# Pooling over four row buffers with sums by halving, and row attention's products over 128 partitions

## The chip, the core and the metric

The kernel is one program on one core of a Trainium2 chip. Its engines are PE (TensorE, matrix products), DVE (VectorE), ACT (ScalarE), POOL (GpSimd) and SP (which issues transfers); they run side by side, each in its own order, and wait for each other at semaphores. The metric is the device time of one execution in microseconds (us). Before the change the median of three runs is 10563.5 us (10551.47 to 10582.28).

## The reference, cut to what matters

The input `x` is 32 rows of 2048 steps of 64 features. Three blocks follow: pooling of every four steps by a softmax, attention over the rows, and a product-key feed-forward block with causal attention. The change lies in the first two.

```python
def tok(x, W):                                  # x [32, 2048, 64] -> [32, 512, 64]
    xr = x.reshape(32, 512, 4, 64)
    att = softmax(xr @ W, axis=-2)              # over the four steps of a group, per feature
    return sum(xr * att, axis=-2)

def attn(x, Wq, bq, Wk, bk, Wv, bv):            # x [R=32, C=512, E=64], 8 heads of 8
    q, k, v = heads(x @ Wq.T + bq), ...         # each [H=8, C=512, R*8=256]
    q = softmax(q, axis=-1) * 256 ** 0.5        # over the 256 features of a column and head
    k = softmax(k, axis=-2)                     # over a head axis of 8 in the layout used
    context = einsum('bhnd,bhne->bhde', k, v)
    out = einsum('bhnd,bhde->hbne', q, context)
    return back_to(out, [R, C, E])

h = tok(x, W)
h = h + attn(layernorm(h), ...)
h = h + ffn(layernorm(h), ...)                  # untouched by the change
```

In `attn` the reference moves the axes so that the softmax of the keys and the sum of `context` run over the 8 heads and the sums over `d` and `e` run over 32 rows times 8 features. The kernel takes the 512 columns in four blocks of 128 and in each block two halves of 64 columns, called `f`; a sum over one half and the 8 heads gives one context.

## The kernel before, in words

**Stage A, pooling** (lines L410, L551, L628, L636, L1011, L1016, L1286 to L1310). A loop over the 32 rows, two rows to a turn (`u` = 0, 1), in two buffers `raw`. For each row SP loads 512 KB (L410) as 128 partitions by 1024 elements; it waits for `a_raw_free`, which DVE raises once the sum over that buffer's weighted values is done (L1307). PE transposes the row in 8 pieces (L628), ACT copies them out of PSUM (L1011), PE multiplies by a block-diagonal `w_tok2` (L636), DVE takes the largest of four (L1292) and subtracts it (L1294), ACT takes exponentials (L1016), POOL multiplies them by the row (L551), and DVE sums exponentials (L1302) and weighted values (L1307) over the four steps, with a reciprocal (L1304) between and a product (L1310) behind. DVE does L1292 and L1294 for both rows of a turn, then the sums for both. The sums are reductions whose innermost step is 64 elements apart.

**Stage B, row attention** (L643 to L716, L1020 to L1040, L1317 to L1396). A loop of four turns, one for each block of 128 columns. DVE centres and scales 32 rows (L1320 to L1335). Then eight groups of four rows: PE transposes four pieces of 64 columns into 64 partitions (L652), ACT copies (L1027), PE multiplies by the 64x192 matrix of queries, keys and values (L662), DVE adds the bias and lays the result out by heads in `qkv` (L1343). PE's order within a group is transposes, a wait for ACT's copy, products; the next group's transposes come behind them. After the groups DVE finds the largest keys (L1352) and queries (L1355), PE turns and spreads the maxima, and ACT takes the exponentials of queries (L1030) and keys (L1033). PE then makes the contexts: for each half `f` and each half `m` of the features, 8 products over that half's 64 partitions (L687, 256 columns), and 8 more by a column of ones (L692) that give the keys' sums. PE transposes the queries (L701), ACT copies them (L1038), PE multiplies by the scaled contexts (L714) and DVE adds the pooled values (L1394).

**Stage C** is the layer norm behind both (from 908 us), and then the main loop over the 32 rows, from about 1090 us to the end. No line of it is changed.

No planner sets the order: it is written out by hand in each engine's block, and `nc.Fori` repeats it.

Of the kernel before, what the change touches and what calls it, by code (L numbers as in the profile page):

```python
# [12 lines left out]
ACT = mybir.ActivationFunctionType  # L13
AX = mybir.AxisListType

P = 128
R, N, E, POOL = 32, 512, 64, 4
H = 8
# [109 lines left out]
def build(nc, x, keysvals, tables, w_tok, w_qkv, b_qkv, wqpk_t, pk_t, w_q, w_o, kept, kept_ln, split_i, split_j, rsums, out):  # L128
    ctx = ExitStack()
    with ctx:  # L130
# [24 lines left out]
        raw = work[:, 0:2048].rearrange("x (u c) -> x u c", u=2)  # L155
# [17 lines left out]
        qkv = work[:, 7296:13440].rearrange("x (t h r d) -> x t h r d", t=3, h=H, r=R)  # L173
# [62 lines left out]
        wqkv_s = sb("wqkv_s", [E, 3 * E])  # L236
# [16 lines left out]
        MISC, SIM, U, ACC, PT, O = 0, 1, 2, 4, 6, 7  # L253

# [9 lines left out]
        a_raw_in = [sem(f"a_raw_in{u}") for u in range(2)]  # L264
# [20 lines left out]
        b_kshift = sem("b_kshift")  # L285
        b_kexp = sem("b_kexp")
# [108 lines left out]
        def _(sp):  # L395
# [4 lines left out]
            sp.dma_start(wqkv_s[:], w_qkv).then_inc(weights_in, 16)  # L400
# [6 lines left out]
            with sp.Fori(0, R // 2) as r2:  # L407
                for u in range(2):
                    sp.wait_ge(a_raw_free, r2 * 2 + (u + 1))
                    sp.dma_start(raw[:, u].rearrange("x (b c) -> x b c", b=NB),  # L410
                                 x[r2 * 2 + u, :, :].rearrange("(b p q) f -> p b (q f)", b=NB, p=P)
                                 ).then_inc(a_raw_in[u], 16)
# [90 lines left out]
        def _(pool):  # L503
            nc.gpsimd.memset(w_tok2[:], 0.0).then_inc(const_made, 1)
# [42 lines left out]
            with pool.Fori(0, R // 2) as r2:  # L547
                for u in range(2):
                    pool.wait_ge(a_exp, r2 * 2 + (u + 1))
# [60 lines left out]
        def _(pe):  # L610
            pe.wait_ge(const_made, 13)
            pe.wait_ge(weights_in, 16 * 8)
# [10 lines left out]
            with pe.Fori(0, R // 2) as r2:  # L623
                for u in range(2):
                    pe.wait_ge(a_raw_in[u], r2 * 16 + 16)
                    pe.nop(nofuse=True)
                    for j in range(8):
                        last = nc.tensor.transpose(ps[:, 4 * u + j // 4, (j % 4) * P:(j % 4 + 1) * P],  # L628
                                                   raw[:, u, j * P:(j + 1) * P], ident[:])
                    last.then_inc(a_t_ps, 1)  # L630
                    pe.wait_ge(a_t_sb, r2 * 2 + (u + 1))
# [1171 lines left out]
```

## Time and profile before

| what | value |
|---|---|
| median of the runs, us | 10563.5 |
| the profiled execution: its time, its span, us | 10593.97, 10592.1 |
| stage A, from the first load of a row to the last product of DVE, us | 13.09 to 402.74 |
| stage B, four turns, us | 402.74 to 908.08 |
| layer norm, lists and loads ahead of the main loop, us | 908.08 to about 1090 |
| main loop, us | about 1090 to 10592.1 |
| busy over the whole span: PE, DVE, ACT, POOL | 86%, 81%, 65%, 68% |
| busy in stage A: PE, DVE, ACT, POOL | 146.89, 261.02, 67.85, 74.97 us of 389.65 |
| busy in stage B: PE, DVE, ACT, POOL | 341.53, 172.23, 60.49, 0.00 us of 505.34 |
| granted PE clock as a share of 2.4 GHz, A, B, main loop | 0.66, 0.54, 0.94 |

How to read it: the shares over the whole span are those of the main loop, which is nine tenths of the time. The stages that the change touches have other limits, so they are read from their own stretches. The engines' busy times there are far below the length of the stage, so the stages are chains of waits, and the question is which engine works while the others wait.

### The profile page before, as it was taken

What the parts mean: (1) busy time and instruction counts of PE and PEld (TensorE: products, weight loads), DVE (VectorE), ACT (ScalarE), POOL (GpSimd) and SP (SyncE); (2) the same over time, 40 slices, a digit from 0 to 9 for tenths busy, and PEclk for the clock granted to TensorE, in tenths of its full rate; (3) what the DMA queues carried; (4) which work ended last, traced back from release to release, by engine and by line L of the source; (5) the groups of instructions that cost most, each with busy time, mean ns of one, the idle gap of its engine ahead of it and who ended that gap; (6) DMA issues with size and microseconds to landing.
All of it is one profiled execution on the core that took longest, in us unless ns stands there. A gap on an engine that the chain in (4) does not pass through costs nothing.

```text
span 10592.1 us, 172780 instructions
## 1 busy us (share of the span) xinstructions
PE 9074.5 (86%) x31892; PEld 4642.3 (44%) x31892; DVE 8596.6 (81%) x31218; ACT 6894.2 (65%) x16950; POOL 7231.4 (68%) x6271
## 2 busy tenths in 40 slices
PE   3563799999999999999999999999999999998499
PEld 3452344444444444444444444444444444444245
DVE  6536888888888888888888888888888888888573
ACT  1111677777777777777777777777777777776375
POOL 2102677777777777777777777777777777776673
PEclk6555899999999999999999999999999999999797
DMA  1001555555555555555555555555555555554352
GB/s 46 20 0 44 132 129 128 127 125 131 129 128 127 126 131 130 120 130 126 128 126 126 128 131 126 131 127 124 127 128 127 126 128 124 133 129 113 84 128 61
DMA packets 759321, 1213.67 MB, mean 115 GB/s; under 512 B 154608, under 2 KB 556208, under 8 KB 758160
## 3 DMA queue, kind: packets, MB, share of 16 engines
q1 hardware_dynamic: 531856, 781.31, 31.1%
q0 software_dynamic: 198656, 407.24, 16.2%
q10 hardware_dynamic: 27648, 12.60, 0.7%
q8 instruction: 367, 6.01, 0.3%
q14 instruction: 794, 6.50, 0.2%
HBM read 1124.78 MB, written 75.83 MB: 113 GB/s over the span
## 4 chain that ended last, share of the span: by engine, by line
PE 34%; DVE 24%; POOL 15%; issue 11%; DVEq 9%; ACT 4%; DMA 2%; ACTq 0%; POOLq 0%; SPq 0%
POOL arena L588 14%; PE ps L809 14%; DVE arena L1603 5%; PE ps L853 4%; PE ps L791 4%; DVE arena L1437 2%; PE ps L878 2%; DVEq L1539 2%; DVE onehot L1532 2%; DVE arena L1584 2%; PE ps L866 2%; DVE onehot L1541 2%; DMA arena<-keysvals,rows 1%; DVE arena L1586 1%; DVE neg_max L1688 1%
## 5 line engine op out<-in xcount | busy, mean ns | idle before, releaser
L588 POOL DMA_INDIRECT arena<-keysvals,rows x6144 | 7072.0, 1151 | 2264.3 <-issue 2039.3
L809 PE MATMUL ps<-arena,table 128*128 128x512 f32 x10240 | 5473.9, 616 | 20.3 <-DVE arena L1603 8.8
L1109 ACT ACTIVATE arena<-ps 128x512 f32<-128x512 f32 x5120 | 3082.2, 603 | 1573.7 <-PE ps L791 1535.8
L1603 DVE SCALAR_TENSOR_TENSOR arena<-arena 128x1024 f32<-128x1024 f32 x2560 | 3114.1, 1218 | 293.4 <-ACT arena L1109 278.5
L1120 ACT ACTIVATE arena<-arena,weight 128x128 f32<-128x128 f32 x6144 | 2707.7, 504 | 510.4 <-DMA arena<-keysvals,rows 401.6
L809 PEld LDWEIGHTS ps<-arena,table 128*128 128x128 f32 x10240 | 2020.0, 198 | 1171.6 <-issue 995.2
L791 PE MATMUL ps<-cells,pick 120*128 120x512 bf16 x5120 | 2020.0, 395 | 389.4 <-ACT arena L1109 364.9
L791 PEld LDWEIGHTS ps<-cells,pick 120*128 120x128 bf16 x5120 | 568.8, 111 | 1276.2 <-issue 1260.6
L853 PE MATMUL ps<-arena 64*128 64x128 f32 (+3 forms) x2048 | 893.0, 519 | 209.4 <-ACT arena L1154 205.9
L878 PEld LDWEIGHTS ps<-arena 128*128 128x128 f32 x5120 | 770.3, 201 | 521.7 <-issue 521.7
L1688 DVE TENSOR_REDUCE neg_max<-ps 128x1 f32<-128x128 f32 (+3 forms) x1024 | 497.3, 486 | 494.5 <-PE ps L855 489.1
L1154 ACT ACTIVATE arena<-ps,neg_max 128x128 f32<-128x128 f32 (+3 forms) x1024 | 526.3, 514 | 385.4 <-DVE neg_max L1688 340.1
L853 PEld LDWEIGHTS ps<-arena 64*128 64x128 f32 x2048 | 325.8, 199 | 1001.5 <-issue 999.7
L878 PE MATMUL ps<-arena 128*128 128x64 f32 x5120 | 716.4, 273 | 0.0
L1584 DVE TENSOR_REDUCE arena<-arena 128x64 f32<-128x1024 f32 x384 | 465.7, 1213 | 51.5 <-ACT arena L1120 51.4
L866 PE MATMUL ps<-ident,arena 128*128 128x128 f32 x2560 | 489.8, 292 | 0.0
L1164 ACT COPY arena<-ps 128x128 f32<-128x128 f32 (+3 forms) x1024 | 465.8, 455 | 1.3 <-PE ps L866 1.3
L1586 DVE TENSOR_REDUCE arena<-arena 128x64 f32<-128x1024 f32 x384 | 463.9, 1208 | 0.0
L1532 DVE TENSOR_TENSOR onehot<-onehot 128x448 f16<-128x448 f16 (+2 forms) x1164 | 343.6, 295 | 101.1 <-issue 5.0
L1437 DVE MATCH_REPLACE8 arena<-top,arena 128x64 f32<-128x64 f32 x2056 | 402.6, 208 | 0.0
L556 POOL TENSOR_TENSOR arena<-arena 128x2048 f32<-128x2048 f32 x4 | 14.4, 3617 | 539.4 <-DVE arena L1416 539.4
L1083 ACT COPY code_wide<-codes 128x864 f16<-128x864 f16 x384 | 354.3, 923 | 18.7 <-DVE onehot L1541 17.5
(205 smaller groups left out, 8754.9 us busy)
## 6 DMA issues: line engine op xcount, KB each, us to landing
table<-tables SPq DMA_DIRECT2D x640, 512.0 KB
cells<-split_i SPq DMA_DIRECT2D x320, 768.0 KB
arena<-keysvals,rows POOLq DMA_INDIRECT x6144
cells<-split_j SPq DMA_DIRECT2D x960, 64.0 KB
rsum_wide<-rsums SPq DMA_DIRECT2D x160, 256.0 KB
split_i<-parts SPq DMA_DIRECT2D x320, 96.0 KB
split_j<-parts SPq DMA_DIRECT2D x160, 192.0 KB
arena<-x SPq DMA_DIRECT2D x32, 512.0 KB, 3.8
```

The costliest lines, as they stand in the source:

```text
L588: pool.indirect_dma_start(gathered[:, n % SLOTS, s, :], None, keysvals[:, :], bass.IndirectOffsetOnAxis(ap=rows[:, k.odd, b, at:at + 1], a ...
L791: nc.tensor.matmul(ps[:, U + c % 2, :], pick[:, at % 2].rearrange("x j i -> x (j i)"), cells[:, half, at // 2, :], start=True, stop=True). ...
L809: nc.tensor.matmul(ps[:, bank, :], table[:, n % 2, c % PIECE, :], ring[:, c // SEL % RING, c % SEL, :], start=(c % CH == 0), stop=(c % CH ...
L853: nc.tensor.matmul(ps[:, SIM, 0:w], qt[half, h // 2, b * P:w], kt[half, k.odd, h // 2, 0:w], start=True, stop=False)
L866: last = nc.tensor.transpose(ps[:, PT, j * P:(j + 1) * P], probs[:, s % 2, j * P:(j + 1) * P], ident[:])
L878: last = nc.tensor.matmul(ps[:, O, h * E:(h + 1) * E], probs_t[:, s % 2, j * P:(j + 1) * P], vv[:, k.odd, j, h, :], start=(j == 0), stop=( ...
L1109: nc.scalar.activation(ring[:, c // SEL % RING, c % SEL, :], ps[:, U + c % 2, :], ACT.Exp).then_inc(c_expo, 1)
L1120: last = nc.scalar.mul(weighed[:, :, s], gathered[:, n % SLOTS, s, :], weight[:, k.odd, b, g, s:s + 1])
L1437: nc.vector.match_replace(out=left[(slice(None),) + at], imm_value=LOWEST, in_to_replace=largest[(slice(None),) + at][:, 0:8], in_values=v ...
L1584: red(kk[:, b, g + 1, :], src, AX.X, ALU.add)
L1603: nc.vector.scalar_tensor_tensor(out=e, in0=e, scalar=1.0, in1=e, op0=ALU.is_ge, op1=ALU.mult, accum_out=dense_sum[:, m:m + 1]).then_inc(c ...
L1688: red(neg_max[:, s % 4:s % 4 + 1], ps[:, SIM, 0:(b + 1) * P], AX.X, ALU.max, negate=True).then_inc(c_max, 1)
```

## The change

In stage A the row buffers become four, at four places in `arena`; the loops take four rows to a turn, in two pairs. The two reductions over four steps become two elementwise additions each: steps 0 and 1 plus steps 2 and 3 (128x512 elements) into a new place, then its halves (128x256). In stage B each group's four rows are transposed in two pieces of 128 columns, so that two rows lie one above the other in 128 partitions, and are multiplied by `wqkv2`, which holds the 64x192 matrix twice, block-diagonally, with zeros beside; PE's order puts the next group's transposes ahead of a group's products. The exponentials of the keys are written by half into two tiles `k_alone`, whose other half POOL sets to zero in each turn, so that the context products run over 128 partitions; the values get a tile of their own with a 257th column of ones, so that the sum of the keys is one column of the same product and the separate products by ones go. POOL also clears `wqkv2` at the start.

```diff
-        raw = work[:, 0:2048].rearrange("x (u c) -> x u c", u=2)
+        raw = [work[:, at:at + 1024] for at in (0, 1024, 12288, 13312)]
+        places = work[:, 14336:15360].rearrange("x (u c) -> x u c", u=2)
...
-        qkv = work[:, 7296:13440].rearrange("x (t h r d) -> x t h r d", t=3, h=H, r=R)
+        qkv = work[:, 7264:11360].rearrange("x (t h r d) -> x t h r d", t=2, h=H, r=R)
+        vals = work[:, 11360:13416].rearrange("x (h c) -> x h c", h=H)
+        k_alone = [work[:, at:at + 2048].rearrange("x (h c) -> x h c", h=H) for at in (4864, 13440)]
...
-        wqkv_s = sb("wqkv_s", [E, 3 * E])
+        wqkv2 = sb("wqkv2", [P, 2, 3 * E])
...
+        CONTEXT = [[0, 1], [2, 7]]
...
-            sp.dma_start(wqkv_s[:], w_qkv).then_inc(weights_in, 16)
+            sp.dma_start(wqkv2[0:E, 0], w_qkv).then_inc(weights_in, 16)
+            sp.dma_start(wqkv2[E:P, 1], w_qkv).then_inc(weights_in, 16)
...
-            with sp.Fori(0, R // 2) as r2:
-                for u in range(2):
-                    sp.wait_ge(a_raw_free, r2 * 2 + (u + 1))
+            with sp.Fori(0, R // 4) as r4:
+                for u in range(4):
+                    sp.wait_ge(a_raw_free, r4 * 4 + (u + 1))
...
+            nc.gpsimd.memset(wqkv2[:], 0.0)
...
-                    nc.gpsimd.tensor_tensor(weighted[:, u], expd[:, u], raw[:, u], ALU.mult
+                    nc.gpsimd.tensor_tensor(weighted[:, u % 2], expd[:, u % 2], raw[u], ALU.mult
...
+            with pool.Fori(0, NB) as cb:
+                pool.wait_ge(b_t_ps, cb * 8 + 8)
+                pool.nop(nofuse=True)
+                nc.gpsimd.memset(k_alone[0][E:P], 0.0)
+                nc.gpsimd.memset(k_alone[1][0:E], 0.0).then_inc(b_kzero, 1)
...
-                for g in range(8):
-                    if g >= 2:
-                        pe.wait_ge(b_t_sb, cb * 8 + (g - 1))
+                for g in range(9):
+                    if g < 8:
+                        if g >= 2:
+                            pe.wait_ge(b_t_sb, cb * 8 + (g - 1))
+                            pe.nop(nofuse=True)
+                        for i in range(2):
+                            last = nc.tensor.transpose(ps[:, g % 2, i * P:(i + 1) * P],
+                                                       normed[:, 4 * g + 2 * i:4 * g + 2 * i + 2, :]
+                                                       .rearrange("x r e -> x (r e)"), ident[:])
+                        last.then_inc(b_t_ps, 1)
+                    if g > 0:
+                        pe.wait_ge(b_t_sb, cb * 8 + g)
                         pe.nop(nofuse=True)
...
+                        if g >= 3:
+                            pe.wait_ge(b_qkv_sb, cb * 8 + (g - 2))
+                            pe.nop(nofuse=True)
+                        for i in range(2):
+                            last = nc.tensor.matmul(ps[:, 2 + 2 * ((g - 1) % 2) + i, 0:384],
+                                                    norm_t[:, (g - 1) % 2, i * P:(i + 1) * P],
+                                                    wqkv2[:].rearrange("x i c -> x (i c)"),
+                                                    start=True, stop=True)
+                        last.then_inc(b_qkv_ps, 1)
...
+                pe.wait_ge(b_kzero, cb + 1)
...
                 for f in range(2):
-                    half = slice(f * E, (f + 1) * E)
                     for m in range(2):
                         for h in range(H):
-                            keys = qkv[half, 1, h, 16 * m:16 * (m + 1), :].rearrange("x r d -> x (r d)")
-                            nc.tensor.matmul(ps[:, f, m * 256:(m + 1) * 256], keys,
-                                             qkv[half, 2, h].rearrange("x r d -> x (r d)"),
-                                             start=(h == 0), stop=(h == H - 1))
-                        for h in range(H):
-                            keys = qkv[half, 1, h, 16 * m:16 * (m + 1), :].rearrange("x r d -> x (r d)")
-                            last = nc.tensor.matmul(ps[:, [2, 7][f], m:m + 1], keys, ones[half, 0:1],
+                            last = nc.tensor.matmul(ps[:, CONTEXT[f][m], 0:257],
+                                                    k_alone[f][:, h, m * P:(m + 1) * P], vals[:, h, :],
                                                     start=(h == 0), stop=(h == H - 1))
...
-                    nc.scalar.copy(norm_t[0:E, g % 2, :], ps[0:E, g % 2, :]).then_inc(b_t_sb, 1)
+                    nc.scalar.copy(norm_t[:, g % 2, 0:2 * P], ps[:, g % 2, 0:2 * P]).then_inc(b_t_sb, 1)
...
-                nc.scalar.activation(qkv[:, 1], qkv[:, 1], ACT.Exp).then_inc(b_kexp, 1)
+                for f in range(2):
+                    half = slice(f * E, (f + 1) * E)
+                    last = nc.scalar.activation(k_alone[f][half], qkv[half, 1].rearrange("x h r d -> x h (r d)"),
+                                                ACT.Exp)
+                last.then_inc(b_kexp, 1)
...
-            drain().then_inc(a_raw_free, 2)
+            drain().then_inc(a_raw_free, 4)
...
+            def add_up_places(out_, of, u):
+                of = of.rearrange("x (b q g) -> x b q g", b=NB, q=POOL)
+                two_sums = places[:, u].rearrange("x (b q g) -> x b q g", b=NB, q=2)
+                tt(two_sums, of[:, :, 0:2], of[:, :, 2:4], ALU.add)
+                drain()
+                return tt(out_, two_sums[:, :, 0], two_sums[:, :, 1], ALU.add)
...
-                    red(gden, expd[:, u].rearrange("x (b q g) -> x b g q", b=NB, q=POOL), AX.X, ALU.add)
+                        add_up_places(gden, expd[:, u], u)
...
-                    red(gnum, weighted[:, u].rearrange("x (b q g) -> x b g q", b=NB, q=POOL), AX.X, ALU.add
-                        ).then_inc(a_raw_free, 1)
+                        add_up_places(gnum, weighted[:, u], u).then_inc(a_raw_free, 1)
```

Three places show the order of the instructions. The first is PE in stage B, the groups of queries, keys and values (L652 and L662 before, L667 and L678 now; `normed` lies in `arena`). Before, a group's transposes and its products alternate:

```order
L652 MATMUL ps<-ident,arena 64x128 x4
L655 ISA
L662 MATMUL ps<-wqkv_s,arena 128x192 x4
L652 MATMUL ps<-ident,arena 64x128 x4
L655 REGISTER_ALU
L662 MATMUL ps<-wqkv_s,arena 128x192 x4
```

Now:

```order
L667 MATMUL ps<-ident,arena 128x128 x4
L672 ISA
L678 MATMUL ps<-wqkv,arena 128x384 x2
L667 MATMUL ps<-ident,arena 128x128 x2
L672 REGISTER_ALU
L678 MATMUL ps<-wqkv,arena 128x384 x2
```

The first four transposes belong to two groups; from there on each group's transposes stand ahead of the products of the group before it, and eight products of 192 columns in two groups have become four of 384.

The second place is DVE in stage A, the sums of one row. Before (L1302 the exponentials, L1307 the weighted values):

```order
L1302 TENSOR_REDUCE arena<-arena 128x256
L1304 RECIPROCAL arena<-arena 128x256
L1307 TENSOR_REDUCE arena<-arena 128x256
L1310 ISA
L1310 TENSOR_TENSOR arena<-arena 128x256
```

Now (L1308 and L1310 are the two lines of `add_up_places`):

```order
L1308 TENSOR_TENSOR arena<-arena 128x512
L1310 TENSOR_TENSOR arena<-arena 128x256
L1331 RECIPROCAL arena<-arena 128x256
L1308 TENSOR_TENSOR arena<-arena 128x512
L1310 TENSOR_TENSOR arena<-arena 128x256
L1336 ISA
L1336 TENSOR_TENSOR arena<-arena 128x256
```

Each reduction has become two additions at the same place in the order, and nothing else in the row's work has moved.

The third place is PE in stage B, the contexts between the spreading of the maxima (L676 before, L694 now) and the transposes of the queries (L701, L715). Before:

```order
L676 MATMUL ps<-arena,ones 64x128 x4
L687 MATMUL ps<-arena 128x256 x8
L692 MATMUL ps<-ones,arena 128x1 x8
L687 MATMUL ps<-arena 128x256 x8
L692 MATMUL ps<-ones,arena 128x1 x8
...
L701 MATMUL ps<-ident,arena 128x128 x16
```

Now:

```order
L694 MATMUL ps<-arena,ones 64x128 x4
L705 MATMUL ps<-arena 128x257 x32
L715 MATMUL ps<-ident,arena 128x128 x16
```

The 32 products by a column of ones between the 32 context products are gone. (The trace shows each of these products as two instructions, a transpose as one.)

## Rows read from the trace of the kernel before

**Rows 1.** Stretches, stages A, B, main loop: length, busy PE/PEld/DVE/ACT/POOL, PE clock, DMA.

```profile
13.09:402.74 389.65, 146.89 (x768) 134.87 (x768) 261.02 (x192) 67.85 (x67) 74.97 (x32) 0.66 0.15 43
402.74:908.08 505.34, 341.53 (x1128) 277.07 (x1128) 172.23 (x316) 60.49 (x68) 0.00 (x0) 0.54 0.00 0
1090.00:10592.10 9502.10, 8557.47 (x29928) 4222.24 (x29927) 8019.74 (x29973) 6726.71 (x16757) 7084.84 (x6160) 0.94 0.53 124
```

**Rows 2.** Chain of waits in one turn of stage A: start us, us, what.

```profile
204.89 3.81 DMA arena<-x
...
208.83 1.95 PE ps L628 x8
...
212.13 3.77 PE ps L636 x16
...
218.62 2.04 PE ps L636 x16
...
228.78 3.67 DMA arena<-x
```

**Rows 3.** Timeline, DVE and POOL, same turn: start, us, engine, line, what.

```profile
217.28 1.23 DVE L1294 TENSOR_TENSOR arena<-ps,arena 128x1024 f32<-128x1024 f32 x1
...
219.80 2.34 POOL L551 TENSOR_TENSOR arena<-arena 128x1024 f32<-128x1024 f32 x1 [16.80 <-ACT arena L1016]
220.75 1.22 DVE L1292 TENSOR_REDUCE arena<-ps 128x256 f32<-128x1024 f32 x1 [2.24 <-PE ps L636]
222.04 1.23 DVE L1294 TENSOR_TENSOR arena<-ps,arena 128x1024 f32<-128x1024 f32 x1
223.18 1.91 DVE L1302 TENSOR_REDUCE arena<-arena 128x256 f32<-128x1024 f32 x1
...
226.83 1.78 DVE L1307 TENSOR_REDUCE arena<-arena 128x256 f32<-128x1024 f32 x1
228.81 0.42 DVE L1310 TENSOR_TENSOR arena<-arena 128x256 f32 x1 [0.20 <-issue]
229.16 1.88 DVE L1302 TENSOR_REDUCE arena<-arena 128x256 f32<-128x1024 f32 x1
```

**Rows 4.** Groups of instructions, 395 to 920 us: busy us, mean ns, idle before.

```profile
L1363 DVE TENSOR_TENSOR arena<-ident,arena 128x512 f32<-128x512 f32 x4 | 2.8, 692 | 0.3
```

**Rows 5.** Timeline of the layer norm behind stage B.

```profile
910.57 0.18 DVE L1403 TENSOR_SCALAR arena<-arena 128x32 f32<-128x32 f32 x1
...
927.99 3.62 POOL L556 TENSOR_TENSOR arena<-arena 128x2048 f32<-128x2048 f32 x1 [533.85 <-DVE arena L1416]
930.13 1.51 DVE L1403 TENSOR_SCALAR arena<-arena 128x32 f32<-128x32 f32 x1
```

**Rows 6.** Timeline of stage B's second turn, first and last of its groups.

```profile
543.57 1.03 PE L652 MATMUL ps<-ident,arena 128*64 128x128 f32 x4 [17.38 <-DVE arena L1335]
...
545.41 2.90 PE L662 MATMUL ps<-wqkv_s,arena 64*128 64x192 f32 x8 [0.81 <-ACT arena L1027]
...
581.96 1.28 DVE L1343 TENSOR_TENSOR arena<-ps,bqkv_s 128x128 f32<-128x128 f32 x6 [3.53 <-PE ps L662]
```

**Rows 7.** Timeline of the same turn, exponentials of the keys to the outputs.

```profile
596.34 1.91 ACT L1033 ACTIVATE arena<-arena 128x2048 f32<-128x2048 f32 x1 [1.58 <-DVE arena L1367]
...
598.39 7.16 PE L687 MATMUL ps<-arena 64*128 64x256 f32 x16 [4.54 <-ACT arena L1033]
...
638.59 3.67 PE L701 MATMUL ps<-ident,arena 128*128 128x128 f32 x16
...
643.92 8.60 PE L714 MATMUL ps<-arena 128*128 128x256 f32 x32 [1.66 <-ACT arena L1038]
```

**Rows 8.** Stretches of the same turn, columns as in rows 1.

```profile
598.40:638.60 40.20, 40.20 (x129) 34.29 (x129) 2.54 (x3) 0.00 (x0) 0.00 (x0) 0.50 0.00 0
...
646.00:648.00 2.00, 2.00 (x8) 1.69 (x8) 0.00 (x0) 0.00 (x0) 0.00 (x0) 0.78 0.00 0
```

**Rows 9.** Groups of instructions, 0 to 400 us, columns as in rows 4.

```profile
L516 POOL MEMSET w_side<- 10x1024 f32 x1 | 0.9, 944 | 0.1
```

More of the change, by code:

```diff
@@ L262, in build @@
         done_b = sem("done_b")
-        a_raw_in = [sem(f"a_raw_in{u}") for u in range(2)]
+        a_raw_in = [sem(f"a_raw_in{u}") for u in range(4)]
         a_raw_free = sem("a_raw_free")
@@ L285, in build @@
         b_kshift = sem("b_kshift")
+        b_kzero = sem("b_kzero")
         b_kexp = sem("b_kexp")
@@ L1004, in _ @@
             nc.scalar.copy(w_pair[0:E, :, 1, :], by_head[:, 1, 0:D]).then_inc(side_sb, 1)
-            with act.Fori(0, R // 2) as r2:
-                for u in range(2):
-                    act.wait_ge(a_t_ps, r2 * 2 + (u + 1))
-                    act.nop(nofuse=True)
-                    nc.scalar.copy(raw_t[:, u], ps[:, 4 * u:4 * u + 2, :].rearrange("x s c -> x (s c)")
-                                   ).then_inc(a_t_sb, 1)
-                for u in range(2):
-                    act.wait_ge(a_shifted, r2 * 2 + (u + 3))
-                    act.nop(nofuse=True)
-                    nc.scalar.activation(expd[:, u], shifted[:, u], ACT.Exp).then_inc(a_exp, 1)
+            with act.Fori(0, R // 4) as r4:
+                for two in range(2):
+                    for u in range(2):
+                        act.wait_ge(a_t_ps, r4 * 4 + (2 * two + u + 1))
+                        act.nop(nofuse=True)
+                        nc.scalar.copy(raw_t[:, u], ps[:, 4 * u:4 * u + 2, :].rearrange("x s c -> x (s c)")
+                                       ).then_inc(a_t_sb, 1)
+                    for u in range(2):
+                        act.wait_ge(a_shifted, r4 * 4 + (2 * two + u + 3))
+                        act.nop(nofuse=True)
+                        nc.scalar.activation(expd[:, u], shifted[:, u], ACT.Exp).then_inc(a_exp, 1)
             act.wait_ge(done_a, 1)
@@ L1311, in _ @@
             drain().then_inc(done_a, 1)
+            nc.vector.memset(vals[:, :, 256:257], 1.0)
             def wide(v, shape, axis):
@@ L1342, in _ @@
                             r0 = 4 * g + 2 * s
-                            last = tt(qkv[:, t, :, r0:r0 + 2, :].rearrange("x h r d -> x r h d"),
+                            dst = (qkv[:, t, :, r0:r0 + 2, :] if t < 2 else
+                                   vals[:, :, r0 * HD:(r0 + 2) * HD].rearrange("x h (r d) -> x h r d", r=2))
+                            last = tt(dst.rearrange("x h r d -> x r h d"),
                                       ps[:, bank + s, 0:384].rearrange("x (i t h d) -> x i t h d", i=2, t=3, h=H)
@@ L1380, in _ @@
                 for f in range(2):
-                    nc.vector.reciprocal(k_rsum[:, 2 * f:2 * f + 2], ps[:, [2, 7][f], 0:2])
+                    for m in range(2):
+                        nc.vector.reciprocal(k_rsum[:, 2 * f + m:2 * f + m + 1], ps[:, CONTEXT[f][m], 256:257])
                 drain()
@@ L1384, in _ @@
                     for m in range(2):
-                        last = ts(context[:, f, m, :], ps[:, f, m * 256:(m + 1) * 256],
+                        last = ts(context[:, f, m, :], ps[:, CONTEXT[f][m], 0:256],
                                   k_rsum[:, 2 * f + m:2 * f + m + 1], float(R * HD) ** 0.5, ALU.mult, ALU.mult)
```

95 lines of the change are left out of this document (42 added, 53 removed).

## The prediction

> **What bounds the kernel now.** I read the stretches by stage first: the change touches 389.7 us of stage A and 505.3 us of stage B, and what it saves there comes off the end one for one, since the 9502 us of the main loop start only when both are done [rows 1]. In neither stage is an engine full (DVE 261.0 of 389.7 us, PE 341.5 of 505.3), so next I read who waits for whom.
>
> The chain of one turn of stage A begins and ends with a load: the next row is issued when DVE has done L1307 on the buffer, takes 3.81 us, and then come transposes, copy, products, DVE and so on, in a ring. One turn is 228.78 - 204.89 = 23.9 us, and there are 16 [rows 2]. In it DVE has a stretch without a gap, the sums: 229.16 - 223.18 = 5.98 us for a row. L1302 is 1.91 us of it, L1307 1.78; from L1292 to the next L1302 are 2.43 us, the price of a row's maxima and differences [rows 3]. So DVE needs 2 x (5.98 + 2.43) = 16.8 of 23.9 us; the rest is the load and PE's start behind it.
>
> In stage B the timeline of one turn has two long stretches. The eight groups go from 543.57 to 581.96 + 1.28 = 583.24: 39.7 us, with PE waiting for each copy [rows 6]. The contexts go from 598.39 to 638.59: 40.2 us, of which PE is busy in all [rows 7, 8]. The striking row is the clock: 0.50 of 2.4 GHz, that is 1.2 GHz, through 40.2 us without a gap, with products over 64 partitions. The transposes of the queries, over 128, start at 638.59, and between 646 and 648 the mean clock is 0.78: it rose at 648 - 2 x (0.78 - 0.50) / 0.50 = 646.9, 8.3 us after them [rows 7, 8]. So I take it that products over 64 partitions hold the lower level and products over 128 raise it about 8 us after they begin.
>
> The Trainium skill bears on that row (TensorE: Matmul & The Clock Gate, Part 1: The HAM clock gate): it has the gate follow how busy the engine has lately been, and a busy one at 2.4 GHz. This trace disagrees for half the partitions: fully busy, and 0.50 [rows 8].
>
> **Stage A, part by part.** Four buffers: the load is no longer in the ring, since a row is asked for two turns ahead and lands in about 3.8 us [rows 2]. The wait of 12 us before the transposes goes, and what is late next is DVE, or the ring through PE.
>
> Sums by halving: an addition of 128x512 f32 is 0.692 us [rows 4], one of 128x256 is 0.42, like L1310 [rows 3]. With the 0.07 us between two instructions of which one waits for the other (221.97 to 222.04 [rows 3]), 0.69 + 0.07 + 0.42 = 1.18 stands in the place of L1302's 1.91 and of L1307's 1.78. A row's sums become 5.98 - 0.73 - 0.60 = 4.65, and DVE needs 2 x (4.65 + 2.43) = 14.2 us a turn. The ring through PE that remains is DVE 2.43, the exponential 1.29 (from L1294's end at 218.51 to POOL's start at 219.80 [rows 3]), the copy 1.35 (210.78 to 212.13), products 3.77, transposes 1.95, copy 1.35, products 2.04 [rows 2]: 14.2 us too, 15.9 if both sets of products run at 3.77. So with nothing else a turn is about 14.2.
>
> But POOL's multiplication, 2.34 us twice a turn, reads SBUF, and each of the new additions has two operands in SBUF; the reductions had one. Trace of before: L1403, a DVE instruction in SBUF that takes 0.18 us alone, takes 1.51 beside POOL's L556 and ends at 931.64, with POOL at 931.61 [rows 5]. Against that, L1294, with one operand in PSUM, began beside POOL's L551 and took its usual 1.23 [rows 3]. Additions with both operands in SBUF beside POOL the trace does not show: they stall by 0, as L1294, or until POOL ends, as L1403. I take L1403, whose operands are in SBUF too. POOL's first multiplication starts 1.29 us after the first row's L1294 and lasts to 3.63; DVE reaches its first addition 2.43 us after that L1294 and stands 1.2 us. POOL's second one is ready by then and slips in between two additions: 2.3 more. A turn is 14.2 + 3.5 = 17.7 us, so stage A gives 16 x (23.9 - 17.7) = 99 us. Without the stall it would give 16 x 9.7 = 155.
>
> The Trainium skill speaks against the additions here (SBUF — State Buffer, Who interferes with whom): a DVE instruction with two SBUF inputs contends with a GpSimd instruction that reads SBUF, a reduction does not. L1403's row shows such a hold for another kind of instruction, and no row shows it for this one; by that rule the turn is the one with the stall, without it the one of 14.2 us.
>
> **Stage B, part by part.** Groups: PE streams the same columns (8 x 192 = 4 x 384), so a group's products are still about 2.6 us at the lower clock [rows 6]; two transposes of 128x128 are 2 x 1.95 / 8 = 0.49 [rows 2]. Since the next transposes stand ahead of the products, ACT's copy lies beside them, and PE goes on at 3.1 us a group, or 1.6 at the upper clock (products of stage A: 3.77 and 2.04 at either [rows 2]). DVE's six additions, 1.28 us [rows 6], fit in 1.6. With 8 us at the lower clock, 1.1 of it the first transposes and copy: (8 - 1.1) / 3.1 = 2.2 groups; the other 5.8 take 9.3; DVE's last ones 1.8. Together 19.1 against 39.7: -20.6.
>
> Keys: two exponentials of 64x2048 in place of one of 128x2048. The price goes by elements in a partition, 1.91 us each, or half of that if it went by all; I take the first: +1.9, on the path, as PE starts when L1033 ends [rows 7]. POOL's zeros: 944 ns for 1024 elements [rows 9], so 1.9 us twice; they start with the last transposes, 15 us before PE needs them: nothing.
>
> Contexts: 64 instructions of 257 columns, and the products by ones go. At the lower clock one is 7.16 / 16 = 0.45 us [rows 7], at the upper half of that, 0.22. 8 us are 18 instructions, the other 46 take 10.1: 18.1 against 40.2, -22.1. The clock stays up or falls while ACT copies the queries; L714's 8.60 us become 7.0 or stay [rows 7]: -0.8, the middle. DVE's two more reciprocals lie beside ACT's copies. A turn: -20.6 + 1.9 - 22.1 - 0.8 = -41.6; four turns: -166 us.
>
> Start: one more clearing (384 elements, some 0.4 us by rows 9) stands ahead of POOL's other constants, for which PE waits: +0.4. The second load of the weights is issued while those are made.
>
> **Sum.** -99 - 166 + 0.4 = -265 us. Against the profiled execution (10593.97) that is 10329; its time is 30.5 us above the median of the runs, and the difference is taken off the median: 10563.5 - 265 = **10298 us**.
>
> **Rivals.**
> 1. DVE's additions run beside POOL without a stall, as L1294 did: stage A gives 155, and the time is 10242. For it: no row shows such a pair held. Against: L1403.
> 2. The clock stays at 1.2 GHz in stage B, because something other than the 64 partitions holds it there (zeros beside the keys, or the gaps between groups). Then groups take 8 x 3.1 + 1.1 + 1.8 = 27.7 (-12.0), contexts 64 x 0.45 = 28.6 (-11.6), with +1.9: -21.7 a turn, -87 in all, and 10378; with rival 1 as well 10322. Against: stage A's `w_tok2` is half zeros too, and its second products run at 2.04 instead of 3.77 [rows 2].
> 3. Slower: the main loop pays. `wqkv2` is 768 bytes longer in a partition than `wqkv_s`, so every tile behind it moves, those that the loop's engines read in each of 32 rows among them. It turns the sign once the loop's 9502 us [rows 1] grow by 265, which is 2.8% or 8.3 us a row; at 4% the time would be 10680. For it only that the loop is long; against: not one of its instructions changes.
>
> **How the numbers follow.** Forecast (stall, clock rises) 0.52; rival 1 0.27; rival 2, either way, 0.15; rival 3 0.03; a gain that is lost to a wait I do not see 0.03. From 10242 to 10378 lie the first three. Below, a clock that rises within 4 us saves 2 us more in each of 8 stretches, 16 us, and a ring that is 1 us shorter another 16: 10210. Above, rival 2 with a turn of 18.4 us in stage A, 11 us more: 10390. What a measurement of this kernel can tell from no change is about 0.3%, 32 us; all but the last two cases lie far beyond it: faster 0.95, same 0.02, slower 0.03.
>
> **What would show it.** Stage A: the transposes no longer wait for a load, a turn near 17.7 us; the first 128x512 addition of a pair far over 0.69 us (stall) or at 0.69 (rival 1). Stage B: clock 1.00 in the later groups and the later contexts, groups 1.6 us apart, contexts about 18 us; groups 3.1 us apart would be rival 2. The main loop's length should be 9502 us, within its spread; if it is not, the sum is wrong whatever the stages do.

## The result, and the profile after

The changed kernel takes 10148.8 us (median of four runs, 10141.2 to 10153.3), the kernel before 10567.3 beside it (10551.5 to 10582.3). The ratio is 0.9603, with an interval of 0.9587 to 0.962: 418 us less, where 265 were forecast, and below the range of 10210 to 10390. The profiled execution took 10141.21 us.

The stretches of the changed kernel by stage (columns as in rows 1) are stage A, stage B, the layer norm and lists behind it, and the main loop:

```profile
13.45:302.25 288.80, 129.77 (x768) 119.75 (x768) 257.91 (x258) 66.20 (x67) 80.08 (x32) 0.75 0.20 58
302.25:628.38 326.13, 177.06 (x680) 130.46 (x680) 172.66 (x325) 61.40 (x72) 14.40 (x8) 0.73 0.00 0
628.38:809.90 181.52, 27.41 (x37) 7.13 (x38) 142.52 (x734) 37.72 (x58) 62.12 (x52) 0.50 0.31 84
809.90:10139.20 9329.30, 8533.40 (x29916) 4217.27 (x29915) 7967.56 (x29818) 6710.51 (x16753) 7048.27 (x6096) 0.95 0.53 126
```

Beside [rows 1], stage A lost 389.65 - 288.80 = 100.9 us (forecast 99) and stage B 505.34 - 326.13 = 179.2 (forecast 166). But the main loop, of which nothing was expected, lost 9502.10 - 9329.30 = 172.8. The counts in its row tell what kind of loss that is: DVE has 29818 instructions there and had 29973, POOL 6096 and had 6160. Work is missing, in a loop of which no line was changed.

The timeline of DVE and POOL in one turn of stage A (start, us, engine, line, what), to be held against [rows 3]:

```profile
128.36 1.22 DVE L1319 TENSOR_REDUCE arena<-ps 128x256 f32<-128x1024 f32 x1
...
132.18 5.11 POOL L559 TENSOR_TENSOR arena<-arena 128x1024 f32<-128x1024 f32 x2 [12.43 <-ACT arena L1031]
133.23 1.84 DVE L1308 TENSOR_TENSOR arena<-arena 128x512 f32<-128x512 f32 x1
135.15 2.42 DVE L1310 TENSOR_TENSOR arena<-arena 128x256 f32<-128x256 f32 x1
...
139.31 0.63 DVE L1308 TENSOR_TENSOR arena<-arena 128x512 f32<-128x512 f32 x1
140.02 0.42 DVE L1310 TENSOR_TENSOR arena<-arena 128x256 f32<-128x256 f32 x1
...
145.57 1.22 DVE L1319 TENSOR_REDUCE arena<-ps 128x256 f32<-128x1024 f32 x1
```

A turn is 145.57 - 128.36 = 17.2 us; the next is 17.5, and the two alternate. The first additions, 1.84 and 2.42, lie beside POOL's two multiplications. These end at 134.53 and 137.29, and the additions 0.5 and 0.3 us behind them; the same forms take 0.63 and 0.42 when POOL is idle. The hold costs 1.21 + 2.00 = 3.2 us a turn (forecast 3.5). The Trainium skill has such a rule (SBUF — State Buffer, Who interferes with whom): a DVE instruction with two SBUF inputs contends with a GpSimd instruction that reads SBUF. These rows now agree for additions (0.42 became 2.42 us).

The timeline of stage B's first turn, to be held against [rows 6, 7], and under it two stretches with their clock, the groups and the contexts (columns as above):

```profile
316.72 1.09 PE L667 MATMUL ps<-ident,arena 128*128 128x128 f32 x4 [33.46 <-DVE arena L1362]
...
317.99 2.81 PE L678 MATMUL ps<-wqkv,arena 128*128 128x384 f32 x4 [0.18 <-ACT arena L1042]
...
331.60 1.28 DVE L1372 TENSOR_TENSOR arena<-ps,bqkv_s 128x128 f32<-128x128 f32 x6 [0.23 <-PE ps L678]
...
345.99 3.83 ACT L1050 ACTIVATE arena<-arena 64x2048 f32<-64x2048 f32 x2 [1.58 <-DVE arena L1396]
350.07 16.44 PE L705 MATMUL ps<-arena 128*128 128x257 f32 x64 [6.57 <-ACT arena L1050]
366.35 1.91 PE L715 MATMUL ps<-ident,arena 128*128 128x128 f32 x16
...
371.14 8.83 PE L728 MATMUL ps<-arena 128*128 128x256 f32 x32 [2.88 <-ACT arena L1057]
```

```profile
316.70:332.90 16.20, 14.60 (x48) 8.33 (x48) 10.22 (x48) 2.98 (x8) 3.61 (x2) 0.88 0.00 1
...
350.00:366.20 16.20, 16.13 (x64) 13.78 (x65) 0.73 (x1) 0.00 (x0) 0.00 (x0) 0.85 0.00 1
```

The groups last from 316.72 to 331.60 + 1.28, 16.2 us where they were 39.7; the contexts 16.3 where they were 40.2, at a mean clock of 0.88 and 0.85 (in the other three turns up to 17.0 and 16.7 us). Of the 16.2 us each, 16.2 x (1 - 0.88) / 0.50 = 3.9 and 4.9 were at 1.2 GHz, the rest at 2.4 (in the other turns some 5 to 5.6). The exponentials take 3.83. The outputs are 8.83, a little more than the 8.60 of before.

**What the main loop lost.** At the end of each row DVE compares two sums for each head and raises flags where they differ by too much; every engine then reads the flags and jumps into `repair_head`, which does a head of that row again, exactly. The jump and the bounds read:

```python
SUM_ERROR = 0.25
SUM_LIMIT = 2.5e5
with eng.If(eng.value_load(flags[0:1, D:D + 1], min_val=0, max_val=1) > 0):
```

So whether this work is done depends on the data. One line of `repair_head` is POOL's, 64 indirect loads. Of the kernel before, these loads (durations least/median/greatest in ns, first and last start in us), the wait ahead of the first of them in the timeline, and the stretch around them:

```profile
L571 POOL DMA_INDIRECT arena<-keysvals,r_rows x64: 940/944/953, 9808.3 to 9911.3; - x64
```

```profile
9808.34 0.94 POOL L571 DMA_INDIRECT arena<-keysvals,r_rows  x1 [48.13 <-DVE r_rows L1644]
```

```profile
9780.00:9930.00 150.00, 5.73 (x14) 2.85 (x15) 48.73 (x153) 3.12 (x8) 65.09 (x69) 0.50 0.12 31
```

POOL waits 48 us for DVE to choose the rows and then loads for 103 us one behind the other, and PE works 5.73 of 150 us: the pipeline over rows stands still for one repair. In the changed kernel this line has no instruction (there are 64 fewer of POOL's). The theory to test is that the sums of stage A, added in another order, round differently, so that the one repair no longer fires. Its rival was the forecast's own third one with its sign turned: the same loop runs faster because its tiles or its code moved.

### The profile page after: what moved, and what is told of

Read it like the earlier page. It is cut to its first block, busy times and chain, and to the rows that moved or that the text cites. A ratio compares the mean times of both kernels' runs of the same rounds, so it can differ in the third digit from the quotient of the medians.

```text
span 10139.2 us, 171548 instructions
## 1 busy us (share of the span) xinstructions
PE 8868.8 (87%) x31432; PEld 4475.6 (44%) x31432; DVE 8541.8 (84%) x31136; ACT 6877.2 (68%) x16950; POOL 7214.8 (71%) x6216
## 3 DMA queue, kind: packets, MB, share of 16 engines
q0 software_dynamic: 196608, 403.05, 16.6%
## 4 chain that ended last, share of the span: by engine, by line
PE 35%; POOL 20%; DVE 18%; issue 12%; DVEq 9%; ACT 3%; DMA 2%; POOLq 0%; ACTq 0%; SPq 0%
POOL arena L602 20%; PE ps L823 15%; PE ps L867 5%; PE ps L805 4%; DVE arena L1633 3%; PE ps L892 3%; DVEq L1569 2%; DMA arena<-keysvals,rows 2%; DVE arena L1467 2%; PE ps L880 2%; DVE onehot L1562 2%; DVE onehot L1571 1%; DVE arena L1614 1%; DVEq L1309 1%; PE ps L759 1%
## 5 line engine op out<-in xcount | busy, mean ns | idle before, releaser
L1102 ACT COPY code_wide<-codes 128x864 f16<-128x864 f16 x384 | 354.0, 922 | 17.6 <-DVE onehot L1571 17.5
L759 PE MATMUL ps<-w_side,norm_rows 74*128 74x512 f32 x512 | 277.6, 624 | 93.7 <-ACT arena L1095 89.1
```

## The experiments

**The kernel before without the repair.** It leaves the repair out: the bounds are such that no flag rises.

```diff
-SUM_ERROR = 0.25
-SUM_LIMIT = 2.5e5
+SUM_ERROR = 1e9
+SUM_LIMIT = 3e38
```

> The kernel before with the bounds of its check of sums so wide (error 1e9, limit 3e38) that no head is ever repaired; it leaves out the repair and nothing else. Theory A (172.9 us of the gain are the one repair of a head that the kernel before runs at 9800 to 9930 us and the changed one does not): main loop 9329 us in place of 9502, time 10567 - 173 = 10394 us, no indirect loads of L571. Rival B (the main loop runs faster in the changed kernel because its tiles lie elsewhere or its clock is higher): main loop stays near 9502 less the few us that the repair itself would be worth, time over 10540.

Measured: 10401.2 us (10397.1 to 10405.3) beside 10563.5, ratio 0.9851 (0.9834 to 0.9867), 162 us less. Its main loop:

```profile
1089.40:10399.00 9309.60, 8515.51 (x29916) 4205.77 (x29915) 7965.69 (x29818) 6719.05 (x16753) 7031.20 (x6096) 0.95 0.52 126
```

PE, DVE, ACT and POOL have exactly the counts of the changed kernel, and the loop is as short, though tiles and code lie as before. The rival falls. (The expectation was 10394 us.)

**The changed kernel with one repair forced**, of one head in the row before the last:

```diff
+                    if k.reg is None and k.off == R - 2:
+                        ts(checks[:, 2, 0:1], checks[:, 2, 0:1], 0.0, None, ALU.mult)
+                        drain()
                     red(checks[:, 1, 0:1], checks[:, 2], AX.X, ALU.min)
```

> The changed kernel with the check of row 30 made to report head 0, which is then repaired once (the repair computes the same again). Theory A: main loop longer by about 173 us, 10149 + 173 = 10322 us, with 64 indirect loads in the repair. Rival B: the main loop's gain has another cause, and a repair costs no more than the some 60 us that POOL is busy with its 64 loads: 10210 or less.

Measured: 10290.5 us (10283.5 to 10297.8), ratio to before 0.9747 (0.9731 to 0.9764): 141.7 us above the changed kernel, where 173 were expected. The loads are back (columns as for the same loads above), and with them the counts of the loop (columns as in rows 1):

```profile
L585 POOL DMA_INDIRECT arena<-keysvals,r_rows x64: 938/944/952, 9781.7 to 9884.7; - x64
```

```profile
810.30:10284.70 9474.40, 8529.91 (x29928) 4218.27 (x29927) 8016.90 (x29974) 6712.06 (x16757) 7101.14 (x6160) 0.94 0.52 125
```

With a repair in both kernels the change is worth 273 us, with none in either 10401.2 - 10148.8 = 252; 265 were forecast.

**Stage B alone**: the changed kernel with two buffers and reductions, as before, in stage A.

```diff
-        raw = [work[:, at:at + 1024] for at in (0, 1024, 12288, 13312)]
+        raw = [work[:, at:at + 1024] for at in (0, 1024, 0, 1024)]
...
-            drain().then_inc(a_raw_free, 4)
+            drain().then_inc(a_raw_free, 2)
...
-                        add_up_places(gden, expd[:, u], u)
+                        red(gden, expd[:, u].rearrange("x (b q g) -> x b g q", b=NB, q=POOL), AX.X, ALU.add)
```

(and the same for `gnum`)

> The changed kernel with stage A as before in its order and arithmetic: two row buffers (each used twice in the loop of four) and the sums by reductions. Stage A back at 390 us, stage B 326 us as in the changed kernel. If the products over 128 partitions change the scores enough that no head needs a repair: 10149 + 101 = 10250 us, and no repair. If it is the sums by halving that change it: the repair runs, 10250 + 173 = 10423 us.

Measured: 10468.4 us (10458.8 to 10472), ratio 0.9912 (0.9896 to 0.9929). Stage A ends at 404.2, near the 402.74 of before, stage B is 326.5 us, as in the changed kernel, and the repair is there:

```profile
L585 POOL DMA_INDIRECT arena<-keysvals,r_rows x64: 938/944/953, 9691.4 to 9794.4; - x64
```

So stage B's new products don't decide the repair. The time is 45 us above the expectation: the main loop is 9554.7, against 9502.1 before, with one repair in both.

**Four buffers, but reductions.** The sums of the changed kernel are the reductions of before:

```diff
-                        add_up_places(gden, expd[:, u], u)
+                        red(gden, expd[:, u].rearrange("x (b q g) -> x b g q", b=NB, q=POOL), AX.X, ALU.add)
```

(and the same for `gnum`)

> The changed kernel with four row buffers but the sums by reductions, as before. If additions with two operands in SBUF stand behind POOL's multiplication and reductions do not: POOL back at 2.34 us each, no DVE instruction held, a turn of stage A 16.8 us (DVE's own work) against 17.2, so stage A 282 us or a little less, 10142 us without a repair. If the halving saved what its durations say and the long ones are something else (slow operands): a turn as long as 16.8 plus whatever holds DVE now, 3.0 us, 19.8, and 10190. With a repair 173 us more in either case.

Measured: 10360.9 us (10357.8 to 10366.3), ratio 0.9813 (0.9796 to 0.9829), 46 us above the 10315 expected with a repair. The repair is back, from 9573.5 to 9676.5. Stage A ends at 301.4, as in the changed kernel with its 302.25. Its timeline, where DVE sums beside POOL:

```profile
133.99 4.78 POOL L559 TENSOR_TENSOR arena<-arena 128x1024 f32<-128x1024 f32 x2 [12.50 <-ACT arena L1031]
135.04 1.95 DVE L1329 TENSOR_REDUCE arena<-arena 128x256 f32<-128x1024 f32 x1
...
138.74 1.82 DVE L1334 TENSOR_REDUCE arena<-arena 128x256 f32<-128x1024 f32 x1
```

The reduction with one input takes its usual time beside POOL, while the additions wait for POOL. Halving therefore wins nothing in stage A: what it saves alone (1.33 us a row, by the forecast's working) the hold takes back. Stage B alone, which differs from this kernel by its two buffers only, ends stage A at 404.2: the four buffers are worth 102.8 us, all that the stage gained. The main loop is again long:

```profile
811.80:10360.70 9548.90, 8564.64 (x29928) 4226.10 (x29927) 8016.01 (x29973) 6733.63 (x16757) 7042.75 (x6160) 0.94 0.51 124
```

**The same with 16 drains ahead of the main loop**, which only move what follows in DVE's program:

```diff
+            for _ in range(16):
+                drain()
             drain().then_inc(done_a, 1)
```

> The kernel with reductions (run before, 10361 us with its repair, main loop 9549 us against 9502 in the kernel before and 9474 in the forced repair) and 16 drains of DVE between stage A and stage B, as many instructions as the reductions have fewer, so that DVE's main loop lies at the same place of its program as in the changed kernel. Theory C: the 6.4 us that DVE stands at its look-up (L1566) once in each turn of the loop, with nothing it waits for, come from where the loop's instructions lie: they go, main loop near 9480, 10361 - 70 = 10291 us with the repair (50 to 75 less). Rival D: they belong to the sums by reductions or to the values: nothing changes, 10362.

Measured: 10281.9 us (10271.8 to 10294.9), ratio 0.9746 (0.9729 to 0.9762), 79 us less where 50 to 75 were expected, with the repair still there (9492.5 to 9595.6). The main loop:

```profile
810.00:10270.80 9460.80, 8533.33 (x29928) 4213.61 (x29927) 8018.75 (x29973) 6718.59 (x16757) 7097.91 (x6160) 0.94 0.51 125
```

DVE's waits from 1100 to 9100 us (waiter and waited for: us in total, times, longest us), of the kernel without the drains, with them, and of the changed kernel:

```profile
DVE onehot L1566 <- issue: 83.3, 13, 7.3
```

```profile
DVE onehot L1568 <- issue: 11.1, 10, 3.5
```

```profile
DVE onehot L1565 <- issue: 14.1, 11, 2.5
```

Thirteen times DVE stood about 6.4 us at one place of the loop, waiting for nothing that the profile shows, and with the drains it does not; the loop is 88 us shorter. In these two kernels, then, the place of the loop in DVE's program decides this. What DVE waits for there, no run shows. Stage B alone has this wait too (82.6 us), more than its 45 us above the expectation; the changed kernel has not.

**One sum of four by reduction**, the first, so that POOL is busy beside an instruction that it doesn't hold:

```diff
-                        add_up_places(gden, expd[:, u], u)
+                        if u == 0:
+                            red(gden, expd[:, u].rearrange("x (b q g) -> x b g q", b=NB, q=POOL), AX.X, ALU.add)
+                        else:
+                            add_up_places(gden, expd[:, u], u)
```

> The changed kernel with one of four sums of a pair, that of the first row's exponentials, by a reduction again. In the changed kernel it is this sum alone that meets POOL's two multiplications (its additions take 1.84 and 2.42 us in place of 0.69 and 0.43). If the hold is the matter: POOL back at 2.34 us, no addition held, DVE's work 17.2 - (1.84 + 0.07 + 2.42) + 1.91 = 14.8 us a turn, so stage A shorter by 16 x 2.4 = 38 us, near 250 us, unless PE's ring (14.2 to 15.9 us) is then the bound: 25 to 38 us. If the additions are slow for another reason, the next ones are slow in its place and stage A keeps its 289 us. The whole: 10149 - 38 = 10111 us without a repair, 10255 to 10275 with one, since the sums are rounded otherwise; up to 50 us more if DVE stands in the main loop as in the kernel with reductions.

Measured: 10288.6 us (10273.3 to 10300.6), ratio 0.9752 (0.9736 to 0.9768). Stage A does what was expected and ends at 265.8, 36.4 us earlier, with turns of 14.8 and 15.0. Its timeline, and the loads of its repair:

```profile
135.06 4.79 POOL L559 TENSOR_TENSOR arena<-arena 128x1024 f32<-128x1024 f32 x2 [10.02 <-ACT arena L1031]
136.12 1.95 DVE L1330 TENSOR_REDUCE arena<-arena 128x256 f32<-128x1024 f32 x1
...
139.81 0.63 DVE L1308 TENSOR_TENSOR arena<-arena 128x512 f32<-128x512 f32 x1
```

```profile
L585 POOL DMA_INDIRECT arena<-keysvals,r_rows x64: 938/944/947, 4553.2 to 4656.2; - x64
```

The addition behind POOL runs at 0.63. But a repair fires, and at 4553 us, in another row than before, so the gain is lost at the end. The time is 13 us above the 10255 to 10275 expected with a repair; DVE stands at the look-up again, 55.2 us in 27 waits. This run shows the cause best: with a quarter of the sums in the other order, the flag rises elsewhere.

**Contexts over 64 partitions again**, with keys and values as they now lie:

```diff
-                                                    k_alone[f][:, h, m * P:(m + 1) * P], vals[:, h, :],
+                                                    k_alone[f][half, h, m * P:(m + 1) * P], vals[half, h, :],
```

> The changed kernel with the context products over the 64 partitions that hold keys, in the same number and with the column of ones; the zeros are still written but not multiplied. If products over 64 partitions hold the lower clock: clock 0.50 through the contexts, 64 instructions x 0.45 = 28.6 us in place of 16.4, and the queries' transposes and outputs behind start at the lower clock too: 12 to 14 us a turn, 48 to 56 in all, 10149 + 52 = 10201 us. If the clock follows PE's busy time alone: contexts stay at 16.4 us, 10149 us.

Measured: 10187.4 us (10177.6 to 10193.6), ratio 0.9649 (0.9633 to 0.9666), 38.5 us above the changed kernel; stage B is 363.4 us, 37.3 more (48 to 56 were expected; a product took 26.2 / 64 = 0.41 us, not 0.45). The contexts in the timeline, and the stretch around them:

```profile
352.19 26.20 PE L706 MATMUL ps<-arena 64*128 64x257 f32 x64 [6.56 <-ACT arena L1051]
```

```profile
350.30:378.00 27.70, 25.81 (x64) 20.14 (x64) 2.49 (x2) 1.64 (x1) 0.00 (x0) 0.50 0.00 1
```

The same instructions with the same columns stay at 1.2 GHz through 26.2 us, where zeros beside the keys give a mean of 0.85. The Trainium skill's rule (TensorE: Matmul & The Clock Gate, Part 1: The HAM clock gate) ties the gate to how busy the engine has been; by it the two kernels would run alike here, and these rows disagree: PE is busy 25.81 of 27.70 us at 0.50. Of the 23.9 us that the contexts lost a turn, 9.8 come from the 128 partitions and 14 from the products by ones that went.

**Groups without the look-ahead**: PE's order as before (transposes, wait for the copy, products), the rest as changed.

```diff
-                for g in range(9):
-                    if g < 8:
+                for g in range(8):
...
+                    pe.wait_ge(b_t_sb, cb * 8 + (g + 1))
```

> The changed kernel with PE's order in the eight groups as before (a group's transposes, the wait for ACT's copy, its products), still in 128 partitions. If the saving in the groups comes from both the clock and the order: the copy (0.37 us and two hand-overs, some 0.7) stands open in every group, 2.3 us a group at the upper clock in place of 1.53, 8 x 0.75 = 6 us a turn, 24 in all: 10173 us. If the order alone made the saving: a group near 4 us, 20 us a turn, 80 in all, 10230.

Measured: 10161.7 us (10154 to 10199.8), ratio 0.9636 (0.9612 to 0.966); stage B is 354.0 us, 27.9 more. Four groups of its timeline, and the stretch of the first two:

```profile
406.57 2.90 PE L676 MATMUL ps<-wqkv,arena 128*128 128x384 f32 x4 [0.61 <-ACT arena L1040]
...
410.50 2.90 PE L676 MATMUL ps<-wqkv,arena 128*128 128x384 f32 x4 [0.61 <-ACT arena L1040]
...
414.54 1.53 PE L676 MATMUL ps<-wqkv,arena 128*128 128x384 f32 x4 [0.71 <-ACT arena L1040]
...
417.00 1.53 PE L676 MATMUL ps<-wqkv,arena 128*128 128x384 f32 x4 [0.71 <-ACT arena L1040]
```

```profile
405.30:414.50 9.20, 7.31 (x14) 3.53 (x14) 2.27 (x11) 1.12 (x3) 0.00 (x0) 0.51 0.00 0
```

PE waits 0.71 us for each copy, and a group takes 2.46 us at the upper clock, against 1.5. In this turn and the next the clock also rises later: through the first 9.2 us it is 0.51, and two groups take 3.9 to 4.0 us; in the other two turns only one group does. So the order of PE is 28 of stage B's 179 us, by both. The medians differ by 13 only; the runs of this kernel alone lie up to 46 us apart, so the stage's own length says more.

**Better versions.** In the first, DVE sums the exponentials of both rows before POOL may multiply (a new semaphore `a_den` in the place of `a_exp`), and does the reciprocals beside POOL:

```diff
-                    pool.wait_ge(a_exp, r4 * 4 + (u + 1))
+                    pool.wait_ge(a_den, r4 * 2 + (u // 2 + 1))
...
+                        last = add_up_places(pair[u][0], expd[:, u], u)
+                    last.then_inc(a_den, 1)
```

> The changed kernel with the same additions in the same tree, in another order: DVE sums the exponentials of both rows of a pair first, and only then lets POOL multiply both; the reciprocals stand beside POOL. If what DVE loses in stage A is the hold of its additions by POOL (4.3 us of instructions that should take 1.1, less what POOL waits): a turn is 4.86 (maxima, differences) + 2.5 (sums of both) + 4.9 (POOL's two, with 3.4 of reciprocals beside) + 2 x 1.8 = 15.8 us in place of 17.2, stage A 22 us shorter, some 267 us, and 10149 - 22 = 10127 us; no repair, since nothing is rounded otherwise, and DVE's main loop lies where it lay. If the additions are slow for another reason: 17.2 us a turn or more, 10149.

In the second, PE also starts the contexts of a half when that half's exponentials are done:

```diff
-                pe.wait_ge(b_kexp, cb + 1)
-                pe.nop(nofuse=True)
...
+                    pe.wait_ge(b_kexp, cb * 2 + (f + 1))
+                    pe.nop(nofuse=True)
```

> As the one before, and PE waits for the exponentials of the keys by half: the contexts of the first half start when ACT has done the first of its two instructions, 1.91 us earlier in each of four turns. 4 x 1.9 = 7.6 us less: some 10119 us. If the contexts wait for something else (POOL's zeros, which end 15 us earlier) nothing changes against the run before.

The changed kernel ran again beside them:

> The changed kernel once more, as what the two before it are compared with on the same chip: 10149 us, stage A from the first load to its end 289 us, no repair.

Measured: 10144.2 us (10137.6 to 10161.7), 10127.1 (10116.9 to 10140) and 10171.5 (10156.7 to 10184.5); ratios to before 0.9594 (0.9575 to 0.9613), 0.9575 (0.9556 to 0.9593) and 0.9616 (0.9598 to 0.9633). All three add by halving throughout, and none repairs. The same kernel thus has medians of 10148.8 and 10171.5 in two sets of runs: differences of 20 us between kernels of different sets say little, and the lengths of stages say more. The first version's timeline:

```profile
143.33 0.43 DVE L1311 TENSOR_TENSOR arena<-arena 128x256 f32<-128x256 f32 x1
143.90 4.67 POOL L560 TENSOR_TENSOR arena<-arena 128x1024 f32<-128x1024 f32 x2 [10.84 <-DVE arena L1311]
143.97 3.58 DVE L1334 RECIPROCAL arena<-arena 128x256 f32<-128x256 f32 x2 [0.21 <-issue]
147.47 1.66 DVE L1309 TENSOR_TENSOR arena<-arena 128x512 f32<-128x512 f32 x1
```

POOL's 4.67 us now lie beside the reciprocals; one addition is still held. Stage A ends at 277.2, against 303.0 beside it: 26 us earlier (22 were expected). The second version's timeline:

```profile
321.22 3.84 ACT L1051 ACTIVATE arena<-arena 64x2048 f32<-64x2048 f32 x2 [1.58 <-DVE arena L1399]
...
323.27 15.70 PE L706 MATMUL ps<-arena 128*128 128x257 f32 x64 [4.54 <-ACT arena L1051]
```

The contexts begin 2.05 us after the exponentials do, not 4.1, and stage B is 313.2 us, 13.6 less than beside it (7.6 were expected; the contexts themselves are also some 1 us shorter in each turn: at a mean clock of 0.90 over 15.5 us, 3.1 us of them are at 1.2 GHz, and why is not shown). This version beats both kernels, by 44 us the changed one.

## Why the prediction failed

**The step that failed** is the term for the main loop, which the forecast put at nothing: "The main loop's length should be 9502 us, within its spread; if it is not, the sum is wrong whatever the stages do." It was 9329.3. The forecast, and its third rival too, took the loop's work as given because "not one of its instructions changes". But the loop has a branch on data, and the change alters the data in their last bits: adding steps 0 and 1, and steps 2 and 3, rounds otherwise than the reduction did. All kernels that reduce (before, stage B alone, four buffers with reductions, with and without drains) repair once, late in the loop, unless the repair is left out; all that halve throughout don't, unless it is forced; the mixed one repairs elsewhere. One repair is worth 142 (forced) to 162 us (left out). The trace of before showed it: 64 loads at a line of their own, late in the loop, with PE idle beside them. The forecast took no account of that line, and set no chance aside for work that goes. Taken off its 10298 us, the repair gives 10136 to 10156, and 10148.8 were measured; that this fits so closely is in part luck, since the stages gained 15 us more than forecast and the loop without a repair has its own spread (below).

**Stage A** came out as reasoned: 100.9 against 99, the turn 17.2 to 17.5 against 17.7, and the additions held by POOL 3.2 us against 3.5, so rival 1 (no hold) fell. The forecast did not draw what its own numbers say: DVE needs 16.8 us a turn with the reductions, less than the 17.7 with the halving and its hold. So the halving was worth nothing by time from the start; the kernel with reductions ends stage A at 301.4, the changed one at 302.25.

**Stage B**: 179.2 against 166, 44.8 a turn against 41.6. Groups 16.2 against 19.1 and contexts 16.3 against 18.1: the term mis-sized is the time at the lower clock, 3.9 and 4.9 us in the first turn, up to 5.6 in the others, not 8. With 3.9 and 4.9 the forecast's own prices come near. In the groups (3.9 - 1.1) / 3.1 = 0.9 groups are at the lower clock, and 7.1 at 1.6 us are 11.4: 3.9 + 11.4 + 1.8 = 17.1. In the contexts 4.9 us are 11 instructions at 0.45, and the other 53 at 0.22 are 11.7: 16.6 together. That is 3.5 us a turn more than forecast, and 180 us in all (with the longer times of the other turns some 178). The 8 us were read from a stretch in which PE waits 1.66 us for a copy (L714 in [rows 7]); the changed kernel's PE waits 0.18 us at most in its groups. But in the run without the look-ahead, which waits in every turn, the groups are at the lower clock for some 9 us in two turns and for some 5 in two: what decides it, no run shows. The 2.6 us for a group's products at the lower clock are 2.90 in [rows 6]; with 0.9 groups this weighs 0.3 us. The exponentials' 3.83 are as forecast; the outputs gained nothing, where 0.8 was put. Rival 2 (clock stays at 1.2 GHz) fell with the two clock rows.

**The start** moved by 13.45 - 13.09 = 0.36 us, against 0.4.

**Sum.** On the profiled executions: 0.4 - 100.9 - 179.2 - 0.4 (layer norm) - 172.8 = -452.9, and 10141.21 - 10593.97 is -452.8. The forecast's own terms make 280 of it, against 265. The medians differ by 418 only, since the profiled execution of before lies 27 us above its median and that of the changed kernel 8 below; 418 less the stages' 280 leaves 138 for the loop, near the 142 of the forced repair.

**Open**: the main loops without a repair lie between 9309.6 (before, repair left out) and 9348.1 (the first of the better versions), with 9329.3 and 9343.5 for the changed kernel and the same again. These 38 us stay unexplained; one kernel's runs differ by up to 46.

## What to carry to other kernels

Before the work of a loop is taken as fixed, look in the trace for instructions whose count doesn't fit the loop's turns and in the code for branches on data; a change that only rounds otherwise can switch them. Then time the change with the branch forced the same way in both kernels, or its price hides the price of the edit. And an instruction made shorter by taking two inputs in SBUF is only shorter if GpSimd isn't reading there at that moment (0.42 us became 2.42 here): place it first, then count it.

## What the runs showed of the hardware that was not expected

- The same DVE loop is some 88 us longer or shorter (9548.9 to 9460.8) by 16 drains far ahead of it: 6.4 us at one place in about every turn.
- POOL's next multiplication slips in between two DVE additions, so that the second, 0.42 us long alone, took 2.42, more than the longer one ahead of it (1.84).
- Zeros beside the keys made the contexts faster by a third and more (26.2 to 16.44 us) with no column fewer: products over 64 partitions kept 1.2 GHz, over 128 they left it some 5 us after they began.
- The time that products over 128 partitions spend at 1.2 GHz before they leave it differs from turn to turn: 3.9 to 5.6 us in the changed kernel, some 5 to 9 in its groups without the look-ahead.
